# Routed expert tiles loaded already turned, by transposing transfers into five buffers

### Which function is being tuned?

```
probs = softmax(x @ w_router); topk_w, topk_i = top_k(probs, 2)
coef[t, ex] = topk_w / sum(topk_w) at the two picked experts, else 0
for ex in range(8):
    hid = silu(x @ w_gate[ex]) * (x @ w_up[ex])        # 512 -> 352
    out = out + coef[:, ex:ex+1] * (hid @ w_down[ex])  # 352 -> 512
x = x + out
```

### Which lines change?

SP now loads each tile by two transfers. A transposing transfer takes the 1024 two-byte values of each row and puts them turned into one of five buffers `XT[i % 5]`, ready for the products. A small transfer brings the 16 head words of each row (64 bytes) into one of eight buffers `XS[i % 8]`. `turn_x`, `take_x` and the PSUM tile `TX` are gone. SP waits for the up product of tile i - 5 (semaphore `u_made`) and for add i - 8 in place of add i - 4. PE's `gate_up(i)` waits for the turned tile itself, and `finish(i)` for the head. The stores and loads of the weight pieces move within SP's queue: at step i SP now stores piece i - 7 and loads piece i - 5.

```diff
-        XS = part[0:4]
-        XT = [v.bitcast(F16).rearrange("p (k t) -> p k t", t=P) for v in part[4:6]]
...
+        XS = part[0:8]
+        XT = [v.bitcast(F16).rearrange("p (k t) -> p k t", t=P) for v in part[8:13]]
+        HEADS, RING = len(XS), len(XT)
...
                 for i in range(MT):
-                    if i >= 4:
-                        sp.wait_ge(added, 16 * (i - 3))
+                    if i >= HEADS:
+                        sp.wait_ge(added, 16 * (i - HEADS + 1))
+                    if i >= RING:
+                        sp.wait_ge(u_made, i - RING + 1)
                     row = sp.value_load(r.tab[0:1, 0, i:i + 1], min_val=0, max_val=E * REGION)
-                    sp.dma_start(XS[i % 4][:, :], g.slots[bass.ds(row, P), :]).then_inc(x_in[i % 4], 16)
+                    sp.dma_start(XT[i % RING][:, :, :], g.slots[bass.ds(row, P), HEAD:ROW].bitcast(F16),
+                                 transpose=True).then_inc(x_in[i % RING], 16)
+                    sp.dma_start(XS[i % HEADS][:, :], g.slots[bass.ds(row, P), 0:HEAD]).then_inc(h_in[i % HEADS], 16)
...
-                    if 0 <= i - 4 < pieces.n:
-                        piece_store(i - 4)
-                        if i - 2 < pieces.n:
-                            piece_load(i - 2)
+                    m = i - RING - 2
+                    if 0 <= m < pieces.n:
+                        piece_store(m)
+                        if m + 2 < pieces.n:
+                            piece_load(m + 2)
...
-                def turn_x(i):
-
-                    pe.wait_ge(x_in[i % 4], 16 * (i // 4 + 1))
-                    if i >= 1:
-                        pe.wait_ge(x_out, i)
-                    for c in range(2 * KF):
-                        mm = T(TX[:, c, :], XS[i % 4][:, HEAD:ROW].bitcast(F16)[:, c * P:(c + 1) * P], g.identh[:, :])
-                    mm.then_inc(x_turned, 1)
-
                 def gate_up(i):
 
-                    pe.wait_ge(x_out, i + 1)
+                    pe.wait_ge(x_in[i % RING], 16 * (i // RING + 1))
...
-                    A(XT[i % 2][:, :, :], TX[:, :, :], ACT.Copy).then_inc(x_out, 1)
...
+                    dve.wait_ge(h_in[i % HEADS], 16 * (i // HEADS + 1))
                     e = dve.value_load(r.tab[0:1, 1, i:i + 1], min_val=0, max_val=E - 1)
-                    coef = XS[i % 4][:, bass.ds(e, 1)]
+                    coef = XS[i % HEADS][:, bass.ds(e, 1)]
```

More of the change, by code:

```diff
@@ L808, in layer0_routed @@
         room = g.R[:, :, :].rearrange("p t r -> p (t r)")
-        at = itertools.accumulate([0] + [ROW] * 4 + [KF * P] * 2 + [F0] * 4 + [3 * P // 2] * 4 + [3 * P] * 2 + [T0] * 2)
+        at = itertools.accumulate([0] + [HEAD] * 8 + [KF * P] * 5 + [F0] * 4 + [3 * P // 2] * 4 + [3 * P] * 2 + [T0] * 2)
         part = [room[:, i:j] for i, j in itertools.pairwise(at)]
-        XS = part[0:4]
-        XT = [v.bitcast(F16).rearrange("p (k t) -> p k t", t=P) for v in part[4:6]]
[L813 to L816, removed]
+        XS = part[0:8]
+        XT = [v.bitcast(F16).rearrange("p (k t) -> p k t", t=P) for v in part[8:13]]
+        HEADS, RING = len(XS), len(XT)
+        SG, HF = part[13:15], part[15:17]
+        HH, HL = [v.bitcast(F16) for v in part[17:19]], [v.bitcast(F16) for v in part[19:21]]
+        HT = [v.bitcast(F16).rearrange("p (k t) -> p k t", t=P) for v in part[21:23]]
+        Y = part[23:25]
         spare = room[:, 16 * ROW - 1344:16 * ROW]
@@ L823, in layer0_routed @@
         ZB = sb("ZB", [P, ROW], F32)
-        TX, TH = ps("TX", [P, 2 * KF, P], F16), ps("TH", [P, 8, P], F16)
+        TH = ps("TH", [P, 8, P], F16)
         G, U, O = ([ps(f"{n}{i}", [P, 512], F32) for i in range(2)] for n in "GUO")
@@ L830, in layer0_routed @@
         placed, tabled, scattered, pads = sem("placed"), sem("tabled"), sem("scattered"), sem("pads")
-        x_in = [sem(f"x_in{i}") for i in range(4)]
-        x_turned, x_out = sem("x_turned"), sem("x_out")
+        x_in, h_in = [sem(f"x_in{i}") for i in range(5)], [sem(f"h_in{i}") for i in range(8)]
         g_made, u_made, silu, mult = sem("g_made"), sem("u_made"), sem("silu"), sem("mult")
@@ L932, in _ @@
                     Q.indirect_dma_start(out=g.xd[:, :],
-                                         out_offset=bass.IndirectOffsetOnAxis(ap=XS[i % 4][:, E:E + 1].bitcast(I32), axis=0),
+                                         out_offset=bass.IndirectOffsetOnAxis(ap=XS[i % HEADS][:, E:E + 1].bitcast(I32), axis=0),
                                          in_=Y[i % 2][:, :], in_offset=None, compute_op=ALU.add).then_inc(added, 16)
@@ L964, in gate_up @@
                     e = pe.value_load(r.tab[0:1, 1, i:i + 1], min_val=0, max_val=E - 1)
-                    X = XT[i % 2]
+                    X = XT[i % RING]
                     for bank, hi, lo, made in ((G[i % 2], wgh, wgl, g_made), (U[i % 2], wuh, wul, u_made)):
@@ L1004, in _ @@
                 pe.wait_ge(w_lo, 3 * E)
-                turn_x(0)
                 tile = None
@@ L1008, in _ @@
                     e = gate_up(i)
-                    if i + 1 < MT:
-                        turn_x(i + 1)
                     if i >= 1:
@@ L1030, in _ @@
                     split(e)
[L1032 to L1036, removed]
-                    A(XT[i % 2][:, :, :], TX[:, :, :], ACT.Copy).then_inc(x_out, 1)
-                take_x(0)
                 for i in range(MT):
@@ L1048, in _ @@
                     A(HH[i % 2][:, 0:F0], HF[i % 2][:, :], ACT.Copy).then_inc(hid_hi, 1)
-                    if i + 1 < MT:
-                        take_x(i + 1)
                     m = i - 1
```

### What did one profiled run look like?

The page is one execution under the profiler, slowest core; times in us unless marked ns, Lnnn a source line. Parts: engine busy times, 40 slices in busy tenths (PEclk is TensorE's granted clock), DMA queues, the critical chain, the costliest instruction groups (busy, mean ns, idle before and its releaser), DMA issues. The chain is left out here.

```text
span 2116.5 us, 32410 instructions
## 1 busy us (share of the span) xinstructions
PE 1676.8 (79%) x10550; PEld 978.2 (46%) x10550; DVE 1079.2 (51%) x1990; ACT 620.5 (29%) x1133; POOL 275.1 (13%) x343
## 2 busy tenths in 40 slices
PE   5888888885028888916677778779799999999998
PEld 1223223221015545614234444335577777777776
DVE  5455555552534443313445555555465656656655
ACT  0333333443343333232143333434011112112111
POOL 3111111100732222220111111100000000000000
PEclk7899999997569999965679899899799999999999
DMA  4122222102877776450111111101570000000000
GB/s 150 46 56 56 55 55 55 40 11 63 302 233 181 166 190 158 83 180 36 30 41 31 41 40 40 40 18 34 94 140 11 11 10 0 10 10 0 10 10 10
DMA packets 154181, 145.28 MB, mean 69 GB/s; under 512 B 80204, under 2 KB 116832, under 8 KB 154040
## 3 DMA queue, kind: packets, MB, share of 16 engines
q1 hardware_dynamic: 137704, 109.83, 19.1%
q0 software_dynamic: 15632, 34.30, 7.4%
q10 hardware_dynamic: 768, 0.13, 0.0%
HBM read 61.17 MB, written 41.56 MB: 49 GB/s over the span
## 5 line engine op out<-in xcount | busy, mean ns | idle before, releaser
L1694 PE MATMUL d_bank<-XTh,d_wgu 128*128 (+1 forms) x1408 | 245.2, 274 | 0.0
L1773 ACT ACTIVATE d_SG<-d_bank 128x256 f32<-128x256 f32 x264 | 101.4, 384 | 380.6 <-PE d_bank L1694 301.7
L300 DVE TENSOR_REDUCE a_NM<-a_bn 128x1 f32<-128x512 f32 x256 | 163.5, 686 | 84.1 <-PE a_bn L214 80.6
L1832 DVE SCALAR_TENSOR_TENSOR d_HF<-d_bank,d_SG 128x256 f32<-128x256 f32 x264 | 112.2, 425 | 172.8 <-ACT d_SG L1773 154.4
L1694 PE MATMUL d_bank<-XTl,d_wgu 128*128 (+1 forms) x704 | 192.6, 274 | 0.0
L282 ACT ACTIVATE a_EX<-a_bt 128x512 f32<-128x512 f32 x256 | 143.9, 596 | 149.8 <-PE a_bt L233 149.4
L1694 PEld LDWEIGHTS d_bank<-XTh,d_wgu 128*128 128x128 f16 x1408 | 138.3, 98 | 17.2
L251 PE MATMUL a_bc<-a_EX,a_V 128*64 128x512 f32 x512 | 142.8, 637 | 0.0
L214 PE MATMUL a_bn<-a_B,a_A 97*128 97x512 f16 x256 | 99.9, 422 | 45.4 <-DVE a_NM L300 28.5
L956 PE MATMUL b_TX<-identh,R 128*128 128x128 f16 x312 | 24.7, 224 | 117.8 <-DVE b_wdl L1124 90.2
L1839 DVE TENSOR_TENSOR d_H_l<-d_HF,d_H_h 128x256 f16<-128x256 f32 x264 | 112.4, 426 | 9.0
(11 more groups left out here) (296 smaller groups left out, 3324.4 us busy)
## 6 DMA issues: line engine op xcount, KB each, us to landing
R<-slot_rows SPq DMA_DIRECT2D x39, 264.0 KB, 3.0
b_stage<-in_L_ffn_w_gate SPq DMA_DIRECT2D x8, 704.0 KB, 7.2
b_stage<-in_L_ffn_w_up SPq DMA_DIRECT2D x8, 704.0 KB, 7.5
a_xb<-in_x SPq DMA_DIRECT2D x8, 512.0 KB, 3.7
a_A<-a_H SPq DMA_DIRECT2D x64, 64.0 KB, 2.9
a_B<-a_H POOLq DMA_DIRECT2D x64, 64.0 KB, 2.7
a_CT<-a_CS SPq DMA_DIRECT2D x32, 128.0 KB
b_stage<-in_L_ffn_w_down SPq DMA_DIRECT2D x8, 512.0 KB, 5.5
```

The costliest lines, as they stand in the source:

```text
L300: self.nc.vector.tensor_reduce(self.NM[:, s * cols:(s + 1) * cols], self.bn[s % 2][:, :].rearrange("p (k n) -> p k n", k=cols), AX, ALU.ma ...
L1694: mm = MM(b[:, w * CH:(w + 1) * CH], wgu[:, f, w, KF * s + k, :], X[m][:, k, toks], start=(w == 0 and k == 0 and i == 0), stop=(k == KF - ...
L1773: nc.scalar.activation(SG[k % 3][:, :], GU[(f + 3) % 4][:, 0:CH], ACT.Silu, scale=1.0 / WS).then_inc(silu, 1)
L1832: V.scalar_tensor_tensor(out=HF[:, :], in0=b[:, CH:2 * CH], scalar=1.0 / WS, in1=SG[k % 3][:, :], op0=ALU.mult, op1=ALU.mult).then_inc(mul ...
```

### What were the times without the change?

| what | value |
|---|---|
| runs of the kernel before, us | 2127.55, 2104.62, 2120.12; median 2120.12 |
| the profiled execution, us | 2118.32 |
| its span in the trace, us | 2116.5 |
| busy share of the span: PE, DVE, ACT, POOL | 79%, 51%, 29%, 13% |
| mean granted TensorE clock | 0.898 of full speed |
| first and last issue of an add of the tile loop, us from the span's start | 635.84 and 913.97 |

### What happened to the run time?

New time over old: 0.9845, so faster.

The changed kernel takes 2081.84 us (median of 4 runs, 2080.56 to 2085.56), the kernel before 2117.75 us beside it (median of 4 runs). The ratio is 0.9845, with a 95% interval of 0.9808 to 0.9881: 1.6% faster. The profiled execution took 2085.56 us with a span of 2083.4 us, 32.8 us less than the profiled execution before.

The account below looks back on a forecast made before the run. Taken as bound: POOL's chain of adds while weight pieces move, PE behind them. Start -3.5, periods with pieces -17.5 and turns -5.4 sum to -26.4 us against 2118.3, so 2092 us; range of 8 in 10: 2074 to 2124.

Parts of the forecast that it names:

- the chain of adds: POOL's adds, each landing before SP's next step: 7.52 of the 7.82 us period while weight pieces are moved.
- The step that failed: SP's waits: its step still starts when an add lands, as POOL issues the next, at no cost.
- the first regime: The 24 tile periods with weight pieces, 7.82 us each; forecast 7.09 us, saving 17.5 us.
- (a): SP's longer transposing issue sends piece loads 1.31 us later, 2.17 us after the add, which then takes 6.35 us.
- Term (b): Transposing transfer and head keep the DMA engines longer, all in the add's way: 0.74 us more per tile.
- Rival B: Transposing off 256-byte boundaries costs second packets, 2.68 us a tile, adds of 9.41 us; 2154 us, chance 0.15.
- Rival A: Adds don't get faster, slowed by today's other transfers in any order; period 7.9 us, 2111 us, chance 0.35.
- The late load ... is worth only 0.30 us a tile: PE's wait for the tile load, with the late Y, adds only 0.30 us to the adds' 7.52 us.
- The start: Start of the loop: first turn and copy ahead of the gate product go, saving 3.5 us, between 0 and 4.0.
- The turns off PE: In the 12 periods without weight pieces, PE saves 0.45 us each, 5.4 us in all, 0 at the other end.
- It just fits: On PE, turn_h would start 0.45 us earlier, at 859.97, just behind its input's end on DVE at 859.91.

Follow-up runs that it names:

- E5: The changed kernel, with PE reading the next tile's expert number ahead of the hidden turns instead of after them; 2072.78 us, ratio 0.9806.
- E2: The changed kernel with SP's step tied to add i - 4 again, storing piece i - 4 and loading piece i - 2; 2093.18 us, ratio 0.9901.
- E8: E1 (plain tile loads, turns on PE) with the expert number read ahead of the hidden turns; 2073.94 us, ratio 0.9813.
- E6: The kernel before, with two idle row-number reads on SP between tile load and weight pieces, so pieces leave later; 2107.08 us, ratio 0.9967.
- E1: The changed kernel without transposing: features loaded plain into four buffers, still turned on PE, head loaded apart; 2088.2 us, ratio 0.9879 to the kernel before.
- E7: E5 with SP storing and loading the weight pieces ahead of the tile's transposing transfer; 2082.1 us, ratio 0.9847.
- E3: The kernel before, with SP's weight pieces held at each step until POOL has issued the add released with it; 2115.94 us, ratio 1.0014.
- E10: E5 with five idle row-number reads on SP ahead of the piece store, so pieces leave later still; 2109.01 us, ratio 0.9965.
- E9: E5 with two idle row-number reads on SP ahead of the piece store, so pieces leave later; 2079.14 us, ratio 0.9821.

### Why was the prediction right, and where it was not?

Forecast were 2092 us and a mechanism: the chain of adds decides, and it gets shorter. The time came out at 2081.84, and the adds did get shorter. But one step failed, and the terms of the sum were off with opposite signs; that their total came within some 10 us is in part luck.

**The step that failed** is "So SP still starts its step when an add lands, at the very time when POOL issues the next one". SP starts 3.8 us ahead of the add, and waits for PE's up product. I took the old chain as given and asked only what the new waits add. In the changed kernel the chain of adds is no longer the slowest by a margin, although POOL's waits still name the adds in 21 cases. An add starts 1.15 us (median) behind `Y`, and this distance doesn't grow over 20 adds, while PE waits for nothing of any size but its own issue: PE sets the pace, the adds just keep up, and PE's up product is what lets SP go on. (In E5 this distance is 4.6 us: there the adds do hold the regime.) From this follows that (a) was right in kind and wrong in place. I had the piece loads leave 2.2 us after the add; they leave 1.0 us ahead of it. E2, where they leave 2.0 us after it, is close to the kernel that I described. In the prediction's own measure, from an add to SP's next step, it has 6.24 us, and (a) said 6.35: where the step is tied to the adds, (a) has its size. But (a) rested on two adds. Over the other adds of the kernel before, whose piece loads leave 0.2 to 1.7 us behind them, this time varies from 6.5 to 9.4 us in no order that follows the loads. And one add in it, that of 659.36, whose piece loads leave 2.2 us ahead of it, took 6.03: in that step loads ahead of the add did as little harm as loads well behind it, and ahead of it is where the change put them.

**Term (b)**, 0.74 us for the longer DMA time of a transposing transfer, was not paid. In E5 the tile's transfers start with the add, as I had assumed; the sum gave 7.09 us for that period, and it measures 6.39; in E2 6.24 stand against the same 7.09. The term's price of 1.72 us of the engines' time (1.53 + 0.19 for the head) can be checked where no pieces are moved. In the change, 803 to 842 us, the queues (packets, MB, share) show

```profile
q0 software_dynamic: 864, 1.57, 32.1%
q1 hardware_dynamic: 7511, 1.70, 22.9%
```

A tile has 1024 + 128 packets, so 7511 are 6.5 tiles, and 22.9% of 39 us is 8.9: 1.37 us each. In E5, where these transfers fall together with adds, it is 1.67 us (27.4% of 34 us for 6437 packets, 796 to 830 us). So the price was fair (the head's part is 0.18 by its rows, not 0.19), and what was wrong is that it stands in the add's way: E8 with plain loads lands its adds in the same 5.4 us. The Trainium skill's rule in "Advanced Engine Details and Errata", section "X-Bar Transpose (TRN2)", that these transfers are as fast as regular ones, does not agree with 1.37 to 1.67 us against 0.98 of the engines' time; that the time came out near its 2079 us is no support for it, since the excess is there and E8 beside E5 shows it hidden.

**Rival B** is out by the same two numbers: 1.37 to 1.67 us is no more than the 1.53 of line 1613 with the head's 0.19. Pieces off a 256-byte boundary cost no second packet (7511 packets for 1.70 MB are 226 bytes each, near the 235 of a whole tile with its head). The rule of the Trainium skill, "DMA: Bandwidth & Descriptors", section "How a descriptor splits into AXI transactions", from which I estimated 2.1 us, is not visible here either. **Rival A**, adds as slow as before, is out by the landing of 5.7 us.

**"The late load ... is worth only 0.30 us a tile"** was misread as a statement on the load's way. It was 0.30 us only on top of adds that took 7.52; in E6, with faster adds, the period stays at 7.50. The change shortened both at once, and I priced one. The first regime came out better than forecast because PE was left with no wait for a tile.

**The start**: -3.5 forecast, 0.7 measured in place, but the weights were ready 2.3 us later in this execution (DVE's last low half ended at 615.47 + 1.76 = 617.23 us, before at 613.21 + 1.76 = 614.97). Counted from there the second add came some 3 us sooner (23.8 in place of 26.7), and 3.5 were forecast. The step holds. (In the executions of E1, E5, E7 and E8 this end lies anywhere from 610.8 to 615.4 us, so first adds of different kernels are not compared here.)

**The turns off PE**: -5.4 forecast, -2.0 measured. "It just fits" was true and not enough. `turn_h` does come just behind its input, but the gate product then comes 0.87 us behind `turn_h` in place of 0.62. These 0.25 us are lost of the 0.45, and 0.17 a tile was measured (6.58 to 6.41). What stands there is the read of the expert's number: with it moved, 0.33 us are left. That PE's sequencer had been further ahead of the engine before, and so hid a part of the read, would explain the 0.25 and is not shown. Where the read is moved in both, the turns are worth 0.40 us a tile (E8 6.28, E5 5.88), near the forecast's 0.45; the other 0.30 from 6.58 to 5.88 are the read's, and E8 has them without transposing.

In the sum: the first regime gave 30.3 us where 17.5 were forecast, start and turns 2.7 where 8.9 were. The two errors of 12.8 and 6.2 us work against each other.

### What carries over to other kernels?

When one engine's waits are read as worth little because another chain is longer, price that other chain again with the first one gone: two chains of equal length look like one bottleneck and one harmless wait, and an edit that shortens one of them moves the time little. Where a queue issues several transfers per step, their place relative to a transfer whose landing the next step waits for is a knob of its own, to be tried in both directions before work is moved to another engine. And where an engine sets the pace, look for register reads between its instructions, and move them ahead of the wait: here that was worth more than the transposing transfers, which without it could not be told from plain loads.

### What did the runs show of the hardware that was not expected?

The landing of an accumulating indirect transfer depends on when other transfers leave, by 1.6 us, with much the same transfers beside it. Medians from 640 to 790 us, the offset being that of a step's first piece load from the nearest add:

| kernel | piece loads from the add, us | add lands in, us |
|---|---|---|
| before | +1.1 | 6.8 |
| E3 | +1.3 | 6.7 |
| E7 | -0.05 | 6.1 |
| E6 | +1.8 | 6.0 |
| after | -1.0 | 5.7 |
| E5 | some -2.7, some +2.4 | 5.4 |
| E8 | -1.3 | 5.4 |
| E10 | median -1.5, spread from -4.8 to +3.0 | 5.3 |
| E1 | -1.1 | 5.2 |
| E2 | +2.0 | 5.2 |
| E9 | some -2.6, some +2.1 | 5.1 |

In these runs loads that leave 1.1 to 1.3 us after the add's start, while POOL is still issuing it (1.55 us), are the worst neighbours. That their packets are queued ahead of the add's would explain it, and was only argued: the trace's rows don't give the order of packets. The offset alone does not settle the landing: at +1.8 and +2.0 us it is 6.0 and 5.2, at -1.0 and -1.1 it is 5.7 and 5.2. The table mixes kernels that differ in other things; E5 against E7 is the pair that differs in the order alone, and the steps within E6 are the nearest to one that differs in the piece loads.

The read of a register on PE's queue costs up to 0.4 to 0.5 us ahead of the product that needs it (15.6 us over 38 tiles in the change; 0.87 against 0.33 us behind `turn_h` in E5), and 0.3 us with turns on PE (0.62 in E1, 0.33 in E8). It shows as "issue", not as a wait for anything.
